# Match scores of the first six alignment steps copied straight from SBUF to their lanes

## The diff under test

The rows of steps 0 to 5 no longer go through memory. For each of these steps a transfer for each direction (and, from step 2 on, for each half) reads one partition of `thf` or `thr` and writes 32 lanes. That makes 20 transfers of 8 KB: two on SyncE ahead of its first store, ten on ScalarE, eight on SyncE behind the store. The first store holds rows 4 to 12, nine rows of each direction instead of eleven. Its four loads stay on ScalarE and bring steps 6 to 12. SyncE's second store waits for the first store and no longer for these loads. VectorE waits for direct transfers up to step 5, for the loads at step 6, and for the loads of the rest of the block at step 13.

```diff
-    FIRST = 11
+    DIRECT, FIRST = 6, 13
...
+        s_direct = [sem(f"s_direct{k}") for k in range(1 + DIRECT // 2)]
...
+        def direct_of(s):
+
+            return s_direct[s if s < SKEW else 1 + s // 2]
+
+        def direct_rows(eng, s, h):
+
+            for d, t in enumerate((thf, thr)):
+                row = s - SKEW * h if d == 0 else T - 1 - s + SKEW * h
+                lane = 64 * h + 32 * d
+                eng.dma_start(TH[lane:lane + 32, s, :], t[row:row + 1, :, H * h:H * h + H]).then_inc(direct_of(s), 16)
...
             sp.wait_ge(s_thf, NQ)
             sp.wait_ge(s_thr, NQ)
-            store_costs(0, FIRST, s_stored)
-            sp.wait_ge(s_first, 64)
+            direct_rows(sp, 0, 0)
+            store_costs(DIRECT - SKEW, FIRST, s_stored)
+            for s in range(SKEW, DIRECT):
+                direct_rows(sp, s, 1)
+            sp.wait_ge(s_stored, 32)
             store_costs(FIRST, ROWS, s_thw[0])
...
+            act.wait_ge(s_thf, NQ)
+            act.wait_ge(s_thr, NQ)
+            for s in range(1, DIRECT):
+                direct_rows(act, s, 0)
             act.wait_ge(s_stored, 32)
             for h in range(2):
-                lo, hi = span(0, h)
-                hi = min(hi, FIRST)
+                lo, hi = DIRECT, FIRST
                 for d in range(2):
                     lane = 64 * h + 32 * d
                     act.dma_start(TH[lane:lane + 32, lo:hi, :], lane_rows(th_dram, d, h, lo, hi)).then_inc(s_first, 16)
...
-                    if s == 0:
+                    if s < DIRECT:
+                        dve.wait_ge(direct_of(s), 32 if s < SKEW else 128)
+                    if s == DIRECT:
                         dve.wait_ge(s_first, 64)
```

## The program it belongs to

```python
zx = jnp.take(W_embed, x, axis=0) @ W_proj + b_proj
zy = jnp.take(W_embed, y, axis=0) @ W_proj + b_proj
theta = jnp.einsum('bid,bjd->bij', zx, zy)          # match scores, 32 x 128 x 128
...
# V[i,j] = theta[i-1,j-1] + logsumexp(V[i-1,j-1], V[i-1,j]+A, V[i,j-1]+A)
aln = jax.vmap(jax.grad(nw_value, argnums=0))(theta, A)
...
h = aln
h = h + attention(layernorm(h))
h = h + experts(layernorm(h))
```

## The kernel as it stood

| What | Value |
| --- | --- |
| median of 3 runs | 621.52 us |
| the profiled execution's own span | 642.8 us |
| PE busy | 373.1 us (58%) |
| DVE (VectorE) busy | 448.4 us (70%) |
| ACT (ScalarE) busy | 394.3 us (61%) |
| POOL (GpSimd) busy | 303.5 us (47%) |
| alignment, first scan to last scan (L1392) | 30.7 to 176.5 us |
| idle of DVE before the first scan | 7.7 us, ended by D<-th_dram |

### Its profile

One profiled execution on the slowest core, in us unless ns is written; L12 is line 12 of the kernel. 1 busy time (PEld: TensorE's weight loads), 2 busy tenths in 40 slices (PEclk: granted clock), 3 DMA queues, 4 the chain that ended last, 5 costly groups with the idle time before them and its releaser, 6 DMA issues.

```text
span 642.8 us, 14076 instructions
## 1 busy us (share of the span) xinstructions
PE 373.1 (58%) x3595; PEld 326.1 (51%) x3595; DVE 448.4 (70%) x1539; ACT 394.3 (61%) x1176; POOL 303.5 (47%) x478
## 2 busy tenths in 40 slices
PE   3300000000004787877797767998888789999990
PEld 2200000000002565665566557887887789988990
DVE  4499999999957679899977745667656234343662
ACT  3266666665724888898888925556544446555650
POOL 1097979797923112132365440343454545444331
PEclk9999999999999988888888879899999989999996
DMA  5279855141664333352010010111222221214544
GB/s 113 48 143 179 150 109 106 21 87 35 150 153 130 101 116 116 113 150 73 18 35 27 30 47 14 34 48 43 52 59 64 72 58 56 59 53 117 150 131 114
DMA packets 113292, 54.26 MB, mean 84 GB/s; under 512 B 57102, under 2 KB 108942, under 8 KB 113061
## 3 DMA queue, kind: packets, MB, share of 16 engines
q1 hardware_dynamic: 103758, 43.49, 29.0%
q0 software_dynamic: 4320, 8.47, 4.0%
q10 hardware_dynamic: 5136, 1.41, 1.0%
HBM read 29.61 MB, written 24.19 MB: 84 GB/s over the span
## 4 chain that ended last, share of the span: by engine, by line
PE 34%; DVE 27%; issue 12%; ACT 10%; POOL 5%; DMA 5%; another core or an unknown queue 2%; SPq 1%; ACTq 1%; DVEq 1%; POOLq 0%
PE ps L859 18%; PE ps L869 7%; DVE D L1392 5%; POOL D L1213 3%; ACT sq L1071 3%; DVE D L1380 3%; DVE D L1402 2%; DVE ps L1371 2%; PE ps L781 2%; DMA D<-in_tok_x 2%; DVE mn L1525 2%; POOL D L1205 1%; PE ps L791 1%; PE ps L787 1%
## 5 line engine op out<-in xcount | busy, mean ns | idle before, releaser
L859 PE MATMUL ps<-xcol,wspace 128*128 128x128 f32 x1136 | 144.1, 281 | 20.5 <-ACT xcol L1103 15.9
L859 PEld LDWEIGHTS ps<-xcol,wspace 128*128 128x128 f32 x1136 | 134.7, 194 | 25.0 <-ACT xcol L1103 19.0
L1732 DVE TENSOR_TENSOR sq<-sq,ps 128x512 f32<-128x512 f32 x71 | 48.8, 687 | 86.9 <-PE ps L859 43.5
L1253 POOL DMA_INDIRECT xd_dram<-pay,slot x64 | 62.5, 977 | 94.2 <-ACT sq L1109 66.6
L1292 POOL DMA_INDIRECT y_dram<-ybuf,dest x71 | 69.9, 984 | 74.3 <-ACT ybuf L1117 49.5
L1213 POOL TENSOR_TENSOR D<-D 128x256 f32<-128x256 f32 x130 | 95.0, 733 | 0.0
L731 PE MATMUL ps<-zdiag,ones_f 32*128 32x32 f32 x2 | 0.6, 405 | 160.9 <-DVE zdiag L1448 160.9
L731 PEld LDWEIGHTS ps<-zdiag,ones_f 32*128 32x128 f32 x2 | 0.5, 304 | 161.2 <-DVE zdiag L1448 161.2
L1071 ACT ACTIVATE sq<-sq,mn 128x128 f32<-128x128 f32 x256 | 78.0, 393 | 0.0
L869 PE MATMUL ps<-wdn,sq 128*128 x568 | 77.0, 280 | 1.7 <-ACT ybuf L1117 1.6
L1109 ACT ACTIVATE sq<-ps 128x512 f32<-128x512 f32 x71 | 42.3, 596 | 52.6 <-PE ps L859 52.5
(11 more groups left out here) (223 smaller groups left out, 816.1 us busy)
## 6 DMA issues: line engine op xcount, KB each, us to landing
stage<-xd_dram SPq DMA_DIRECT2D x71, 65.0 KB
D<-th_dram SPq DMA_DIRECT2D x14, 208.0 KB, 5.0
g_dram<-D SPq DMA_DIRECT2D x14, 208.0 KB, 4.6
x_dram<-D SPq DMA_DIRECT2D x14, 208.0 KB, 4.7
wspace<-in_w_up SPq DMA_DIRECT2D x8, 256.0 KB, 3.9
wspace<-in_v_up SPq DMA_DIRECT2D x8, 256.0 KB, 4.8
wdn<-in_w_down SPq DMA_DIRECT2D x8, 256.0 KB, 5.1
out<-thf SPq DMA_DIRECT2D x8, 256.0 KB
```

Source lines behind the costliest of these rows:

```text
L859: m = nc.tensor.matmul(ps[:, 3 + half, T * n:T * n + T], w[:, T * n:T * n + T], xcol[c % 2], start=True, stop=True)
L1253: pool.indirect_dma_start(xd_dram, bass.IndirectOffsetOnAxis(slot[:, q, j, k:k + 1], 0), pay[q % 3][:, k, j, :], None).then_inc(s_sc[2 * k ...
L1732: V_.tensor_tensor(hid[c % 2], act_up[c % 2], ps[:, 4, :], ALU.mult).then_inc(s_hid, 1)
```

## On the chip

New time over old: 1.0037, so close to no change.

The kernel with the change took 623.21 us (median of 22 runs, 619.2 to 625.13), the kernel before beside it 621.34 us (22 runs, 617.71 to 624.43). The ratio is 1.0037 with a 95% interval of 1.0022 to 1.0052: slower by 2.3 us by the ratio and by 1.9 us between the medians, where 1.4 us faster was forecast. It lies within half a per cent of before, but outside the range of 617.3 to 622.6 us.

What follows compares the result with a forecast made beforehand. The chain of store, loads and step 0 was taken to bind, ceiling 7.7 us idle; with the store landing at 27.8 us, step 2 begins at 30.9 against 32.31 us, gaining 1.4 us: 620.1 us, range 617.3 to 622.6 us.

Steps and rivals of the forecast that it cites:

- the gate: At step 2: its scan needs ScalarE's edge copy, so it begins about 3.1 us after the store's landing, whatever landed directly.
- the time ScalarE needs for its ten small transfers: On ScalarE's queue beside the store: 0.47 us each by its present issues, ending about 25.6 us.
- the landing of the store: SyncE's first store: today 6.0 us after its issue, forecast to land at 27.8 us with the change.
- The two small transfers ahead of the store: On SyncE: 0.30 to 0.41 us an issue, giving back the 0.6 us that fewer rows save.
- Nine rows instead of eleven: In SyncE's first store: two rows fewer save some 0.6 us.
- the 0.9 us allowed for sharing: Allowance on the first store's landing for ScalarE's ten small transfers running beside it: 0.9 us.
- The way to a slower kernel: Twenty small transfers clog issue at 1 us each, step 2 begins at 34.1 us, 623.5 us; slower was given 0.08.
- The loads of steps 6 to 12 and of step 13: At steps 6 to 13: they do not bind; loads of steps 6 to 12 should land near 32.5 us.
- The second store: SyncE's store for the later loads, which now start from 35.83 us: it moves about 3 us earlier.

## Looking back

### Why the prediction was wrong

**What was right: the gate.** The prediction said that transfers that land early help only steps 0 and 1, because step 2 needs an edge value that ScalarE copies only after it has issued its four loads and made three small copies. That is what happened: steps 0 and 1 started 7.1 us earlier, and step 2 sat idle for 9.14 us until ScalarE's copy. From the start of the loads' issue to step 2 it reckoned 3.1 us; the change shows 3.36 us (30.95 to 34.31 us), as the four loads took 2.15 us to issue and not 1.88 us.

**What failed: the time ScalarE needs for its ten small transfers.** It took 0.47 us each from the loads in the trace, so an end at 25.6 us, well ahead of the store's landing. They ended at 30.91 us. Eight of them took 0.6 to 0.9 us to issue, and this alone would still have been harmless: with SyncE's store put behind its small transfers, ScalarE's ten ended at 27.65 us, before the store of the change can have landed. The rest are two issues of 2.15 and 2.30 us. They came from the store of nine rows that was being worked off at the time: they stayed when SyncE held back its eight small transfers until the store had landed (2.15 and 2.28 us) and went when no store was under way (0.62 and 0.61 us).

The Trainium skill, page "Perfetto Trace Analysis", section "DMA Instruction — HWDGE (DVE, Sync)", says that the recorded time of such an issue includes the wait for a descriptor generator that the queues share and lock, and that descriptors can outgrow its buffer. The lengthening beside a store agrees with a generator or buffer held up by that store; no run here looks into it, and the kernel in which SyncE held its small transfers back shows that competing small issues are not needed for it.

**What else failed: the landing of the store.** The prediction had 27.8 us. In the change itself ScalarE is busy when the store lands, so the trace does not show it. In two kernels that have the same instructions up to the store and in which an engine waits for it, it landed at 28.62 us (SyncE's eight held back) and 28.95 us (ScalarE's ten issued by GpSimd). Three terms were off. The two small transfers ahead of the store cost 1.3 us (21.00 to 22.30 us), not 0.7 us. Nine rows instead of eleven saved nothing instead of 0.6 us: with no small transfer issued beside it, a nine-row store landed 5.66 us after the issue of its second half (27.89 to 33.55 us), as the eleven-row store of the kernel before did (21.25 to 26.91 us). And the 0.9 us allowed for sharing was too much: with ten small transfers beside the store the landing took 5.69 us, with all twenty 6.01 us, so sharing cost at most 0.4 us. These errors partly cancel.

The Trainium skill, page "DMA: Bandwidth & Descriptors", section "Why a DMA increments its semaphore by 16 and not by 1", has a transfer spread over the largest number of engines up to 16 that divides its slowest dimensions. By that rule nine rows use nine engines and eleven use eleven, with one row for each. The equal landing times agree; which engines worked was not read from a trace.

**The main cause, as a sum.** The kernel became slower because ScalarE, busy until 30.91 us with issuing ten small transfers, began its loads and so the edge copy for step 2 later, and because the store itself landed later. Before, the loads' issue began at 26.91 us, and step 2 came 5.40 us later, since the loads had to land and steps 0 and 1 had to run (32.31 us). In the change these no longer stand between, and step 2 comes 3.36 us after the issue begins: 2.04 us saved. But the issue begins at 30.95 us, 4.04 us later. Net 2.0 us lost at step 2, 1.9 us at the last scan, and 2.3 us measured. The steps pass such a delay on unchanged: from step 2 to the last scan it is 144.1 to 144.2 us in the kernel before, in the change and in four of its variants. Of the 4.04 us, 1.7 to 2.0 us are the store's later landing, by the two kernels that show it, and 2.0 to 2.3 us are ScalarE still busy issuing after it. The first part alone eats up nearly all that was saved. The second part is the one shown by taking it away: with the ten transfers issued by GpSimd, and all twenty still running, ScalarE began its loads at 28.95 us, step 2 came at 32.42 us, 0.1 us from the kernel before, and the kernel took 619.18 us against 620.05 us for the kernel before (ratio 0.9984, 0.9963 to 1.0004). From step 2 to the last scan that kernel needed 143.4 us, 0.8 us less than the others, as two longer intervals between scans are missing in it; this part of its gain has another cause, which is not known. With the four loads moved to SyncE instead, step 2 came at 32.46 us and the kernel took 621.13 us (ratio 1.0012, 0.9986 to 1.0038).

**What stays open.** With four small transfers only, for steps 0 and 1, an eleven-row store and SyncE's second store waiting for the first loads as before, step 2 came at 32.30 us and the last scan 0.65 us later than before, yet the kernel took 622.05 us against 619.51 us (ratio 1.0034, 1.0011 to 1.0058). The interval reaches down to 0.7 us; the middle of 2.1 us is not explained.

**The way to a slower kernel was named, and given too little weight.** "ScalarE is free only at 31 us, step 2 begins at 34.1 us and the time is 623.5 us" is nearly what was measured: 30.9, 34.31 and 623.21 us. It came by another sum, a uniform 1 us for each issue. The trace before already hinted at it: the store instruction that took 0.41 us to issue on an idle queue took up to 2.85 us later in that trace, for 26 rows instead of 11 and right behind another store and four loads. From the timeline of SP before:

```profile
68.44 2.85 SPq L518 DMA_DIRECT2D th_dram<-thr  x1
```

**What did not matter.** The loads of steps 6 to 12 and of step 13 did not hold their steps, as forecast: from step 5 past step 13 the scans follow at 1.01 us, but for one interval of 1.56 us behind step 6, which stands there too in the kernels with only four small transfers, whose step 6 waits for no load. The second store was forecast to leave about 3 us earlier than before; it left at 31.88 us, 1.2 us later than before, behind SyncE's eight small transfers, and this did no harm either. Sharing of the DMA engines by twenty transfers of 8 KB was no large cost: with all twenty still running and the issuer of ten changed, step 2 came 1.9 us earlier.

### What to carry to other kernels

ScalarE was held for 9.9 us (21.00 to 30.91 us) by issuing ten small transfers. So before a transfer is put on an engine's queue, read what stands behind it in that engine's order and who waits for it. Here one 0.2 us copy, on which the step chain hung, stood behind the ten. Take the price of an issue from a stretch with the same traffic, not from an idle queue, and place small transfers on an engine that is idle in that stretch. Placing them ahead of the store is no way out where the chain waits for the store: it made the issues short here, but with all of SyncE's small transfers ahead of it the store went out 5 us later and the kernel took 625.19 us in its one run, longer than any other kernel here. And making the first step earlier is worth nothing until the first step that depends on something else can follow.

### What the runs showed of the hardware

- Issues on SyncE and ScalarE lengthen while a store with rows of 512 bytes is under way: about 0.6 us became 1.98 to 2.42 us for two small transfers on each queue, and four loads took 1.88 us alone (72 or 88 KB each), 4.30 us beside a store of 13 rows for each direction (56 KB each) and 4.62 us beside one of 15 rows (72 KB each).
- A transfer of 8 KB from one partition to 32 took 0.58 to 0.64 us to issue on SyncE and ScalarE without a store under way (ScalarE's second one 0.87 us), more than a load of 72 or 88 KB at 0.47 us. On GpSimd it was recorded at 0.50 to 0.53 us beside a store, and the first one, ahead of the store, at 0.73 us.
- A store of nine rows for each direction landed no earlier than one of eleven: both 5.66 us after the issue of the second half, with no small transfer issued beside them.
